# Projections moved into the attention program: a short front, and 42 projection jobs run in pieces between the scores

**Profile.** The page is one execution under the profiler, slowest core; times in us unless marked ns, Lnnn a source line. Parts: engine busy times, 40 slices in busy tenths (PEclk is TensorE's granted clock), DMA queues, the critical chain, the costliest instruction groups (busy, mean ns, idle before and its releaser), DMA issues. The chain is left out here.

```text
span 1043.9 us, 16800 instructions
## 1 busy us (share of the span) xinstructions
PE 927.1 (89%) x5163; PEld 488.9 (47%) x5164; DVE 632.1 (61%) x1269; ACT 473.5 (45%) x990; POOL 277.8 (27%) x496
## 2 busy tenths in 40 slices
PE   5999399999999999999999999967747999999994
PEld 3555254444444344444443444326744655656562
DVE  4763486778887887788877987505571233232331
ACT  2332025667666766676667766762201111111110
POOL 3000411221222122321232132203002545555452
PEclk9999556999999999999999999988557999999997
DMA  5998542533453335442544244005200222222221
GB/s 207 349 355 253 211 75 72 111 65 96 89 132 70 82 97 112 84 101 64 132 89 87 85 101 123 2 20 168 81 1 20 46 45 43 48 40 45 45 40 20
DMA packets 58672, 101.94 MB, mean 98 GB/s; under 512 B 11856, under 2 KB 33104, under 8 KB 57584
## 3 DMA queue, kind: packets, MB, share of 16 engines
q1 hardware_dynamic: 48848, 90.09, 31.2%
q0 software_dynamic: 9760, 11.05, 6.4%
HBM read 63.72 MB, written 36.83 MB: 96 GB/s over the span
## 5 line engine op out<-in xcount | busy, mean ns | idle before, releaser
L733 DVE TENSOR_REDUCE neg_max<-ps_max 128x1 f32<-128x512 f32 (+3 forms) x768 | 427.3, 616 | 89.5 <-PE ps_max L782 60.5
L709 ACT ACTIVATE probs<-ps_bank 128x512 f32<-128x512 f32 (+3 forms) x768 | 363.9, 552 | 167.8 <-PE ps_bank L814 85.9
L788 PE MATMUL ps_max<-k_cross,q_cross 48*128 48x512 f32 x512 | 213.8, 488 | 11.2 <-DVE neg_max L733 0.4
L830 PE MATMUL ps_sum<-probs,values 128*32 128x512 f32 (+3 forms) x1536 | 188.5, 564 | 0.1
L814 PE MATMUL ps_bank<-q_cross,k_cross 50*128 50x512 f32 x512 | 170.6, 443 | 0.0
L1495 PE MATMUL ps_gate<-w_gate,xT_e 128*128 x312 | 150.3, 605 | 1.1 <-ACT xT_e L1452 1.1
L814 PEld LDWEIGHTS ps_bank<-q_cross,k_cross 50*128 50x128 f32 x512 | 85.9, 188 | 90.1 <-ACT probs L709 68.9
L788 PEld LDWEIGHTS ps_max<-k_cross,q_cross 48*128 48x128 f32 x512 | 91.6, 193 | 76.4 <-DVE neg_max L733 68.8
L773 PE MATMUL ps_max<-k_self,q_self 48*128 48x128 f32 (+3 forms) x256 | 85.4, 396 | 25.1 <-POOL mask_q L607 18.7
L1455 ACT ACTIVATE gelu<-ps_gate 128x512 f32<-128x512 f32 x39 | 23.3, 598 | 181.8 <-PE ps_gate L1495 181.8
L1473 DVE TENSOR_SCALAR y_out<-ps_y,slot_weight 128x256 f32<-128x256 f32 x39 | 18.9, 484 | 125.8 <-PE ps_y L1511 125.8
(11 more groups left out here) (198 smaller groups left out, 941.6 us busy)
## 6 DMA issues: line engine op xcount, KB each, us to landing
k_cross<-scr_kc SPq DMA_DIRECT2D x96, 128.0 KB, 4.6
scr_kc<-parts SPq DMA_DIRECT2D x16, 512.0 KB, 6.2
w_gate<-in_gating_w SPq DMA_DIRECT2D x8, 1024.0 KB, 4.9
scr_v<-v_out SPq DMA_DIRECT2D x12, 512.0 KB, 5.6
q_self<-scr_q SPq DMA_DIRECT2D x96, 64.0 KB, 2.2
k_self<-scr_k SPq DMA_DIRECT2D x96, 64.0 KB, 2.2
q_cross<-scr_qc SPq DMA_DIRECT2D x96, 64.0 KB, 2.3
values_in<-scr_v SPq DMA_DIRECT2D x16, 384.0 KB, 6.2
```

Of the source, the lines that this page charges most:

```text
L709: act.activation(probs[step % PROBS][:, head_at(step, i), off:T], bank("score", n, step * GH + i)[:, off:T], ACT.Exp, scale=SCALE)\
L733: dve.tensor_reduce(neg_max[kind][:, c, at:at + 1], scores, AX.X, ALU.max, negate=True).then_inc(max_done, 1)
L788: pe.matmul(take_max_bank("unit", n, u, c)[:, :], rounded(q_cross[n % 2][rows, h % LH, t * P:(t + 1) * P]), rounded(k_cross[n % 2][rows, h ...
L830: ins = pe.matmul(ps_sum[h * VW:(h + 1) * VW, off:T], values[slot][:, step, h * VW:(h + 1) * VW], probs[step % PROBS][:, h, off:T], start= ...
```

**Starting point.**

| | before |
|---|---|
| time, median of 3 (lowest to highest) | 1044.52 us (1042.57 to 1045.22) |
| the profiled execution's own time; its span | 1045.62 us; 1043.9 us |
| busy, share of the span: TensorE, VectorE, ScalarE, GpSimd | 89%, 61%, 45%, 27% |
| first transpose of the normalised x starts | 12.7 us |
| last projection matmuls start | 101.5 us |
| first reduction of the maxima of group 0 starts | 121.4 us |
| first score matmul of group 0 starts | 149.6 us |
| last score matmul of group 15 starts | 689.9 us |

**Computes.**

```python
B, T, C, TC, CC, H = 4, 512, 256, 1024, 128, 16        # D = C // H = 16
xn = layernorm(x)
q, k, v = heads(xn @ Wq + bq), heads(xn @ Wk + bk), heads(xn @ Wv + bv)
att = where(causal, einsum('bhqd,bhkd->bhqk', q, k) * scale, -inf)
y = einsum('bhqk,bhkd->bhqd', softmax(att), v)
qc = heads(xn @ Wcq + bcq)
kc, vc = heads(ctx @ Wck + bck), heads(ctx @ Wcv + bcv)
y = y + einsum('bhqk,bhkd->bhqd', softmax(einsum('bhqd,bhkd->bhqk', qc, kc) * scale), vc)
x = x + y_rows @ Wp + bp
x = x + ffn(layernorm(x))                               # top 2 of 8 experts
```

**Change tried.** The two programs become one. Its front projects the half of batch 0 that the first two groups need (11 jobs), normalises and transposes the x of all four batches, and then computes the maxima of group 0 with 11 more jobs between them. The other 42 jobs are cut into pieces of one contraction chunk each, and one piece runs in every second step of a group, beside the scores (`FILL_CHUNK`). Such a job's result is copied out of PSUM by ScalarE into a raw buffer, split into two parts (or given its bias) by GpSimd, and stored. The pieces have a PSUM bank of their own, and the scores have three banks where they had four. The scratch tiles lie in the memory of the expert weights, which are loaded as far as that memory is free. The row of maxima for the cross scores is turned one step later (`ROWS_AT`).

```diff
+CHUNKS_OF_JOB = {"q": CH, "k": CH, "qc": CH, "kc": 1}
...
+def half_of_batch(b, m):
+
+    jobs = [split_job(b, n, m) for n in ("q", "k", "qc")] + [split_job(b, "kc", m, blk) for blk in range(TC // T)]
+    return jobs + ([] if m else [value_job(b, t) for t in range(0, STEPS, 2)])
+
+
+def front_items():
+
+
+    items = [("stats", 0), ("norm", 0), split_job(0, "kc", 0, 0), ("turn", 0, 0), ("turn", 0, 1),
+             split_job(0, "q", 0), split_job(0, "k", 0), ("stats", 1), split_job(0, "qc", 0), ("norm", 1),
+             split_job(0, "kc", 0, 1), value_job(0, KS), ("turn", 1, 0), ("turn", 1, 1), value_job(0, 0),
+             ("load_self", 0), ("stats", 2), value_job(0, KS + 2), ("norm", 2), value_job(0, 2),
+             ("turn", 2, 0), ("turn", 2, 1), value_job(0, KS + 4), ("stats", 3), value_job(0, KS + 6), ("norm", 3),
+             ("turn", 3, 0), ("turn", 3, 1)]
+    beside = half_of_batch(0, 1)
+    for u in range(SELF_UNITS):
+        items.append(("max", u))
+        if u % 3 == 2:
+            items.append(beside.pop(0))
+            if u == 5:
+                items.append(("load_cross", 0))
+    assert not beside
+    items += [("rows", 0, 0), ("load_ctx", 2), ("load_self", 1)]
+    beside = list(FRONT_OF_1)
+    for u in range(SELF_UNITS, 2 * SELF_UNITS):
+        items.append(("max", u))
+        if (u - SELF_UNITS) % 3 == 0:
+            items.append(beside.pop(0))
+            if u == SELF_UNITS + 6:
+                items.append(("load_cross", 1))
+    assert not beside
+    return items
+
+
+FRONT_OF_1 = [split_job(1, "q", 0), split_job(1, "k", 0), split_job(1, "kc", 0, 0), split_job(1, "qc", 0),
+              split_job(1, "kc", 0, 1), value_job(1, KS)]
...
+FRONT_JOBS = [it for it in FRONT if it[0] in ("split", "value")]
+FILL = [job for b in range(B) for m in range(2) for job in half_of_batch(b, m) if job not in FRONT_JOBS]
+STAGED = FRONT_JOBS + FILL
+STAGED_AT = {job: at for at, job in enumerate(STAGED)}
+SLOTS = 4
+NF = len(FRONT_JOBS)
+RAWS = 2
+
+
+FILL_STEPS = (0, 2, 4, 6, 8, 10)
+FILL_I = 1
+_places = [(n, step) for n in range(NG) for step in FILL_STEPS]
+_chunks = [(f, c) for f, job in enumerate(FILL) for c in range(chunks_of_job(job))]
+FILL_CHUNK = dict(zip(_places, _chunks))
+FILL_DONE = {place: f for place, (f, c) in FILL_CHUNK.items() if c == chunks_of_job(FILL[f]) - 1}
...
 PROBS = 3
 LAG = 2
-BANKS = 4
-ROWS_AT = {1: (0, GH - 1), 0: (KS + 4, 1)}
-BANK_JOBS = [("rows", 0, 0)]
+BANKS = 3
+ROWS_AT = {1: (1, GH - 1), 0: (KS + 4, 1)}
+BANK_JOBS = []
...
+            xnT.append(y_all[:, g:g + 4, :, :].rearrange("p g q f -> p (g q f)").rearrange("p (c t) -> p c t", c=CH))
+        xnT.append(carve(w_gate, half, CH * T).rearrange("p (c t) -> p c t", c=CH))
+        parts = [carve(w_gate, half + (1 + i) * 2 * T, 2 * T).rearrange("p (s t) -> p s t", s=NSPLIT)
+                 for i in range(SLOTS)]
+        raw = [carve(w_gate, half + (1 + SLOTS) * 2 * T + i * T, T) for i in range(RAWS)]
+        ctx_in = [carve(w_gate, half + (2 + SLOTS + i) * 2 * T, TC) for i in range(2)]
+        assert (4 + SLOTS) * 2 * T <= half
...
+        ps_fill = ctx.enter_context(nc.psum_tensor("ps_fill", [P, T], F32))
         ps_sum = ctx.enter_context(nc.psum_tensor("ps_sum", [P, T], F32))
+
+        def front_bank(item):
+            return (ps_bank + [ps_fill])[FRONT_AT[item] % FRONT_BANKS]
...
+            def load_stacks(kind, n):
+
+                stored_through(sp, needed_by(n, kind), sp_passed)
+                if kind:
+                    stacks[n % 2].load_cross(sp, scr, n)
+                else:
+                    sp.wait_ge(stacks[n % 2].ones_set, 2 * LANES)
+                    stacks[n % 2].load_self(sp, scr, n)
+
+            begun = []
+            for item in FRONT:
+                if item[0] in ("split", "value"):
+                    store(item)
+                    begun.append(item)
+                if item[0] in ("load_self", "load_cross"):
+                    load_stacks(("load_self", "load_cross").index(item[0]), item[1])
+                    assert needed_by(item[1], item[0] == "load_cross") < len(begun)
+                if item[0] == "load_ctx":
+                    reached_apart(sp, front_ready, front_count(LAST_CTX[item[1] - 2]), sp_passed)
+                    load_ctx(item[1])
...
+            def store_fill(n, steps):
+
+                for step in steps:
+                    if (n, step) in FILL_DONE:
+                        job = FILL[FILL_DONE[n, step]]
+                        store(job)
+                        begun.append(job)
+                        if job == LAST_CTX[1]:
+                            reached_apart(sp, fill_ready, FILL.index(job) + 1, sp_passed)
+                            load_ctx(3)
+
...
+            def split_fill(n, steps):
+
+                for step in steps:
+                    if (n, step) not in FILL_DONE:
+                        continue
+                    f = FILL_DONE[n, step]
+                    job, at = FILL[f], NF + f
+                    reached_apart(pool, fill_copied, f + 1, pool_passed)
+                    slot_free(pool, at, pool_passed)
+                    if job[0] == "split":
+                        hi, lo = parts[at % SLOTS][:, 0, :], parts[at % SLOTS][:, 1, :]
+                        pool.tensor_copy(rounded(hi), raw[f % RAWS][:, :]).then_inc(fill_step, 1)
+                        pool.wait_ge(fill_step, sum(j[0] == "split" for j in FILL[:f + 1]))
+                        pool.tensor_tensor(rounded(lo), raw[f % RAWS][:, :], hi, ALU.subtract).then_inc(fill_split, 1)
+                    else:
+                        bias = b_row["v" if job[2] < KS else "vc"]
+                        pool.tensor_tensor(values_of(at).rearrange("p g k f -> p k g f"),
+                                           raw[f % RAWS][:, :].rearrange("p (k g f) -> p k g f", k=2, g=H // GH),
+                                           bias[:, :].rearrange("p (o g f) -> p o g f", o=1, g=H // GH)
+                                           .to_broadcast([P, 2, H // GH, GH * D]), ALU.add).then_inc(fill_split, 1)
+
             def group(n, slot, k, prev, nxt):
                 reached_apart(pool, neg_split, n * 2 + 2, pool_passed)
                 mask_probs(n, 0)
+                split_fill(n, (0,))
+                mask_probs(n, 1)
                 send_rows(1, n, slot)
-                mask_probs(n, 1)
                 mask_probs(n, 2)
+                split_fill(n, (2,))
                 mask_probs(n, 3)
                 reached_apart(pool, masked, (n + 1) * KS * GH, pool_passed)
                 if prev:
@@ -670,8 +657,11 @@
                     reached_apart(pool, y_added, n, pool_passed)
                 if nxt:
                     split_maxima(0, n + 1)
+                    split_fill(n, (4, 6))
                     send_rows(0, n + 1, 1 - slot)
+                    split_fill(n, (8,))
                     place_values(n + 1, 1 - slot, k + (slot == 1))
+                    split_fill(n, (10,))
                     split_maxima(1, n + 1)
 
...
+                        if i == FILL_I + 1 and (n, step) in FILL_DONE:
+                            copy_fill(FILL_DONE[n, step])
                     if step == LAG - 1 and prev:
                         copy_sums(1, n - 1)
                     if step == KS + LAG - 1:
                         copy_sums(0, n)
 
-            copy_rows(0, 0)
+            def copy_fill(f):
+
+                act.wait_ge(fill_ready, f + 1)
+                if f >= RAWS:
+                    act.wait_ge(fill_split, f - RAWS + 1)
+                if FILL[f][0] == "split":
+                    _, b, name, m, blk = FILL[f]
+                    act.activation(raw[f % RAWS][:, :], ps_fill[:, :], ACT.Identity, bias=b_col[name][:, m:m + 1])\
+                       .then_inc(fill_copied, 1)
+                else:
+                    act.activation(raw[f % RAWS][:, :], ps_fill[:, :], ACT.Identity).then_inc(fill_copied, 1)
...
+            for item in FRONT:
+                if item[0] == "stats":
+                    measure(item[1])
+                if item[0] == "norm":
+                    norm(item[1])
+                if item == FRONT_JOBS[0]:
+                    dve.wait_ge(b_loaded, 16 * N_BIASES)
+                if item[0] == "split":
+                    split_low(item)
+                if item[0] == "value":
+                    add_value_bias(item)
+                if item[0] == "max":
+                    for c in chunks_of(item[1]):
+                        largest(0, item[1], c)
+            join(0)
+            joins = {last_unit(n, 1) + (JOIN_AFTER if n < NG - 1 else 0): n for n in range(1, NG)}
             for at, job in enumerate(MAX_JOBS):
+                if at < last_unit(0, 1):
+                    continue
...
+            def take_front_bank(item):
+
+                at = FRONT_AT[item]
+                if at >= FRONT_BANKS:
+                    was = FRONT_BANKED[at - FRONT_BANKS]
```

(178 more changed lines are left out.)

382 lines of the change are left out of this document (134 added, 248 removed).

**After the run.** Slower: a run takes 2.6% more time than it did.

The changed kernel takes 1070.34 us, the median of 4 runs (1068.43 to 1077.03), against 1044.87 us before. The ratio is 1.026, with a 95% interval of 1.021 to 1.031. The forecast was 1022 us. The ratios in this document leave out slow executions, those over 1.5% above the fastest of their kernel; that touches one kernel, the changed one with its row turned early, where seven of ten executions are left, with a median of 1048.9 us.

The account below looks back on a forecast made before the run. VectorE's work was taken to bound the front's maxima, and TensorE, not alone, to set the pace from first to last score. Sum: 1044.5 - 62 (front) + 40 (groups) = 1022.5 us; predicted 1022 us, range 995 to 1052 us.

Parts of the forecast that it names:

- a front 62 us shorter: Before the first score: the shortened front lets the first score start near 88 us, 62 us earlier than at 149.6 us.
- 40 us given back in the groups: In the groups: of 63 us of TensorE work for the 42 moved jobs, 40 us land on the path.
- 6 us a group: TensorE price of the 42 jobs: 63 us over ten and a half groups, at 1.1 to 1.9 us per job.
- the waits would take up a part: In the groups' cross steps, TensorE's waits can absorb part of the 63 us of job work; the self steps cannot.
- way to the other side: Slower case: front at low clock until 105 us, pieces in full, 5 us more bank waits: 1068 us; slower had chance 0.22.
- the 43 us: In the front: first half batch ends at 43 us, with first transpose near 12.7 us, then 30 us on VectorE.
- 45 had been allowed: Maxima of group 0 with 11 jobs between: 28 us as before, 8 us of VectorE for jobs, 9 us for low clock.
- 9 us for the low clock: In the front, during group 0's maxima and jobs: a clock of 0.5 for part of it adds 9 us.

**Why the prediction was wrong.**

The forecast was 1022 us, by a front 62 us shorter and 40 us given back in the groups; the kernel took 1070 us. In the profiled executions the front became 40 us shorter and the groups 71 us longer. Both terms of the sum failed: the groups' 40 us held a price for the projection work alone, with no term for the later row and none for the last group, and the front's 62 us went by VectorE's work where TensorE at the low clock set the time.

The main cause of the outcome is the growth of the 16 attention groups, from 541.8 to 613.0 us, and more than half of it comes with two small edits and not from the moved work. These are the row of cross maxima turned one step later and three score banks instead of four: put into the kernel before, without any projection piece, they lengthened the groups by 39.6 us (one run). The growth has three parts of similar size. Each was measured by one edit, and since the two small edits together cost more than the sum of each alone, the sizes depend on which is taken away first:

- **The projection pieces take TensorE time that the groups did not have: 23 us in the traces, 12 to 15 us by the medians.** With the row of maxima turned early again, a group with pieces took 37.2 us; with the pieces' matmuls cut to 32 columns as well, and every copy, split and store left in place, it took 34.6 us. The forecast priced the matmuls at 6 us a group (63 us in all, of which 40 were to show; they kept TensorE busy for 72.7 us). Of a group's 6 us, 2.6 showed; that the rest went into time in which TensorE had waited for VectorE and ScalarE is the likely reading, but no run separates it. So the forecast that the waits would take up a part was right, and the copies and splits are nearly free (0.3 us a group above the 34.3 us of groups without pieces).
- **The row of cross maxima is turned and sent one step later: 17.5 us.** The forecast did not price this edit. Undoing it alone took the changed kernel from 1070.3 to 1051.7 us, and its groups from 613.0 to 595.5 us (24 us less without group 0, whose length followed the low clock of the front in each execution). Groups 11 to 13, without any piece and 37.1 to 37.5 us long with it, fell to 34.3 us. TensorE's weight loads had waited 9.2 us for the transfer of that row in groups 11 to 14. In the kernel before, the same edit gave 1048.1 us (one run) against 1045.8, which the spread of the executions does not tell from nothing: its groups took 33.0 to 33.7 us where the clock stayed up, less than the 33.9 us before, and 34.2 to 40.2 us where it fell.
- **The scores have three PSUM banks instead of four: 17 us.** In the kernel before, this edit alone gives 1062.3 us against 1045.8, and 17.4 us more in the groups of the trace. The forecast named the banks without a term of their own, and its way to the other side allowed 5 us of bank waits; in a normal group they cost 0.4 us. The loss sits in the last group, 25.1 to 38.6 us, where there are no maxima for TensorE to do while ScalarE frees a bank. In all six kernels with three banks the last group took 38.6 to 41.3 us, in both with four 25.0 to 25.1 us. In the changed kernel the fourth bank was not given back, so there its price is taken over from the kernel before.

That is 58 us of the 71. The other 13 us are what the changed kernel with the row early again and the pieces' matmuls cut to 32 columns still loses against the kernel before with three banks: 3.7 us in group 0, 5.0 in groups 1 to 9, 2.7 in the last group and 1.6 in the others; they are not separated by cause. The pieces cost time at the full clock: a group with pieces and the row early took 37.2 us at a granted clock of 1.00. What the two small edits have in common is that the clock falls. After a gap in TensorE's work (at the transfer of the row, or for want of a bank), it goes from 2.4 to 1.2 GHz, and the steps that follow run at that level. In the groups the kernel before spent 32 us at the low clock, the changed one 94 us. In the kernel before with both small edits, a group took 33.7 us at a granted clock of 1.00 and up to 43.2 us at 0.68, and the time was 1087.7 us (one run): 43 us more than before, where the two edits by themselves add 2 and 17. That a gap is what pulls the clock down is read from the order of events in the traces and from the runs that removed the gap; it is not shown beyond that. Why the clock falls in one group and not in the next one like it stays open: in the changed kernel with VectorE's part of the jobs moved back, waits of 1.4 us for the row stand in two groups one after the other, and the clock fell in the first (37.1 us) and stayed at 1.00 in the second (34.3 us).

The Trainium skill, "TensorE: Matmul & The Clock Gate", section "A second HAM failure mode: psum-queue depth-cycling", describes a kernel that cycles through PSUM banks, leaves TensorE idle for short times between groups of matmuls, and so swings between the two clock levels. The traces here agree in part: in the kernel before with one bank less, the last group ran at a granted clock of 0.70 instead of 1.00, but by a single fall of 27 us and not by swings between the levels.

The transfer of the row is two small pieces, but in group 11 it was issued at 534.4 us and TensorE could go on at 541.0 us; in between, the cross stacks of the next group were moving. The Trainium skill, "DMA: Bandwidth & Descriptors", section "Issuing engines are not separate DMA queues", says that transfers started by different engines run on the same 16 DMA engines and interleave. The traces agree: a transfer of the same size and kind, the row of the self maxima, is sent when hardly any stack load is under way and landed after 1.9 us in the median; the row of the cross maxima, sent among the loads, after 5.4 us, and after 6.0 us in the kernel before. So the edit did not make the transfer slower; it issued it 5.1 us after the start of group 11 instead of 3.5. No run took the loads away.

The term of the front was over-sized: 40 us instead of 62. The first reduction came at 47.8 us, near the 43 us that the forecast estimated for the end of the first half batch, so the short projection of half a batch did work as thought. The maxima of group 0 with 11 jobs between them then took 61 us, where 45 had been allowed. TensorE waited for the first cross stack and was busy for 7.1 of 12.5 us. The clock had been low for 10.2 us from 63.1 us; it fell again at 76.7 us, and all that was left ran at 0.5. The forecast allowed 9 us for the low clock. Its sum went by VectorE, but at that clock TensorE is the limit. The window of the profile before, from 130 to 156 us at 0.5, already said so: TensorE was busy for 24.6 of 26 us, more than VectorE's 22.8, and the jobs put matmuls beside the maxima. With VectorE's part of the jobs moved out of the reductions' way, TensorE was busy for 28.8 of 32 us and the first exponential still came at 109.1 us (one run, in which the clock fell 9.5 us earlier).

The strongest way to the other side, given at 1068 us, was a low clock in the front until 105 us with the pieces landing in full and 5 us of bank waits. The time was close and the front as described, but the pieces did not land in full: the late row and the last group took that place, so that 1068 us came so near is luck.

**What to carry to other kernels.**

A change that moves a stage between other work is priced by its small edits too: each resource it takes (here a PSUM bank, and a step of lead for a transfer) should be priced where the slack is least, and that may be the last group, which has nothing else to do. Read the granted clock per group: here a wait of 1 to 2 us did no harm where the clock stayed at 1.00, and the group took 3 to 9 us more where the clock fell behind it. And if groups that hold nothing of the new work got slower too, look for the cause outside the new work first.

**What was not expected of the hardware.**

In the kernel before with the late row and three banks, groups of the same work took 33.7 us and 43.2 us within one execution, at a granted clock of 1.00 and 0.68, with nearly equal busy times of VectorE (27.95 and 28.28 us) and ScalarE (23.86 and 24.19 us). Two edits that cost 2 and 17 us by themselves cost 43 us together. A transfer of 8 KB landed after 1.9 us in the median alone and after 5.4 us among the stack loads. The clock over the 40 slices, in tenths, before and after:

```profile
PEclk9999556999999999999999999988557999999997
```

```profile
PEclk9775899998999999999988987857655999999997
```

After the change the early low stretch begins at slice 2 instead of 5, and new dips lie in the slices of groups 11 to 15 (slices 21 to 27 of 40), where the projection pieces have run out.
